# A Macaron kernel of six sublayers: D u, delta projections, the split of B and the output bias put elsewhere in its scan layer

### What is the reference?

```python
x_and_res = x @ in_proj_w.T + in_proj_b          # 256 + 256 features
x_b, res = jnp.split(x_and_res, [D_INNER], axis=-1)
xc = causal_conv(x_b, conv_w, 4 taps) + conv_b
x_b = silu(xc)                                   # called u below
x_dbl = x_b @ x_proj_w.T                         # 8 + 16 + 16 features
delta, b, c = jnp.split(x_dbl, [DT_RANK, DT_RANK + D_STATE], axis=-1)
delta = softplus(delta @ dt_proj_w.T + dt_proj_b)
a = -exp(A_log)
h_t = exp(delta_t * a) * h_(t-1) + delta_t * b_t * u_t     # for 16 states n
y_t = sum over n of h_t * c_t
y = (y + x_b * D_param) * silu(res)
return y @ out_proj_w.T + out_proj_b
```

### What does the change do?

Four things move, all in the scan layer.

1. **The output bias** (`out_bias`) is no longer added beside conv(1). GpSimd adds it for batch 0 between the first two dBu and the first hC, and for batch 1 after its last hC.
2. **The split of B** leaves GpSimd. TensorE subtracts the bf16 part from the projection in PSUM (`take_off`, with minus the identity in bf16 as weights), and ScalarE rounds the rest (`take_mid`, `take_lo`). At the opening ScalarE takes `take_xdbc(0)` and `take_hi(0)` ahead of the gate of chunk 3 and of u of chunk 2, and the first table change comes after those. decay(0) now stands behind the table changes. For batch 1 the chain lies in steps 1 to 5.
3. **The delta projections** of units 1, 2 and 3 go through `bk23`, the bank of B: unit 1 before the first B, unit 2 in step 7, unit 3 in step 11. B of step 8 and of step 12 waits for ScalarE's copy.
4. **D u** is added in the middle of a unit, one half of the columns at a time (`add_skip`), in steps 7 and 11 (13 and 15 in unit 0), and the first `add_state` of a unit starts the bank. ScalarE copies the sum of the unit before one step earlier (n = 3).

```diff
...
+        minusb = sb("minusb", [4 * NS, 4 * NS], BF16)
...
-                take_gate(act, c)
+                if c + 1 < NC:
+                    take_gate(act, c)
                 if 0 < c < NC - 1:
                     take_u(act, c - 1)
-            take_u(act, NC - 2)
 
...
-        z_of = [bk45, bk67, bk01, bk01]
+        z_of = [bk45, bk23, bk23, bk23]
         xp_of = [bk67, bk01]
...
-            return xnT, wmoe, wproj, wmoe, delta[:, i, :]
+            w = ysb if i == 1 else wmoe
+            return xnT, w, wproj, w, delta[:, i, :]
 
...
-            def split(b):
-                x3 = xdbc[b]
-                pool.wait_ge(m2["xdbc"], b + 1)
-                pool.wait_ge(m2["hi"], b + 1)
-                nc.gpsimd.tensor_tensor(x3[0:4 * NS, :], x3[0:4 * NS, :], s3[b][0:4 * NS, :], ALU.subtract
-                                        ).then_inc(m2["rest"], 1)
...
-            split(0)
+            def out_bias(b):
+                batch = x[:, b * L:(b + 1) * L].rearrange("p (t d) -> p t d", d=D)
+                nc.gpsimd.tensor_tensor(batch, batch, bop[:, :].rearrange("p (o d) -> p o d", o=1).to_broadcast([P, TPB, D]),
+                                        ALU.add).then_inc(m2["bias"], 1)
 
...
+                if k == 0:
+                    pool.wait_ge(m2["dBu"], 2)
+                    out_bias(0)
                 if k == STEPS - 1:
+                    out_bias(1)
                     break
...
-                if k == 7:
-                    split(1)
...
-                elif i == 3:
-                    pe.wait_ge(m2["zc"], 2)
+                elif i == 1:
+                    pe.wait_ge(m1["g"], NC * HV)
                 else:
-                    pe.wait_ge(m2["hi"], b + 1)
+                    k = 4 * i - 1
+                    pe.wait_ge(m2["dBu"], k - k // POOL_EVERY)
                 for r in range(CPB):
...
+            def take_off(b, n, part):
+                pe.wait_ge(part, b + 1)
+                for r in range(CPB):
+                    last = nc.tensor.matmul(xp_of[b][0:n, r * CH:(r + 1) * CH], minusb[0:n, 0:n],
+                                            s3[b][0:n, r * CH:(r + 1) * CH], start=False, stop=True,
+                                            skip_group_check=True)
+                last.then_inc(m2["rest"], 1)
+
             for r in range(CPB):
                 x_proj(0, r)
             dt_proj(0)
+            take_off(0, 4 * NS, m2["hi"])
             dt_proj(1)
             x_proj(1, 0)
+            take_off(0, 2 * NS, m2["mid"])
 
             def spread_B(k):
                 if k % POOL_EVERY == POOL_EVERY - 1:
                     return
                 b = UNITS[k // NS][0]
+                if k > 0:
+                    pe.wait_ge(m2["dBu"], k - k // POOL_EVERY)
                 if k == 0:
-                    pe.wait_ge(m1["g"], NC * HV)
-                else:
-                    pe.wait_ge(m2["dBu"], k - k // POOL_EVERY)
+                    pe.wait_ge(m2["zc"], 1)
+                elif k == 8 or k == 12:
+                    pe.wait_ge(m2["zc"], k // 4)
                 pe.wait_ge(m2["s3"], b + 1)
                 for r in range(CPB):
                     last = nc.tensor.matmul(bk23[:, r * CH:(r + 1) * CH], sel[:, k % NS, :],
                                             s3[b][:, r * CH:(r + 1) * CH], start=True, stop=True)
                 last.then_inc(m2["B"], 1)
 
-            def open_sum(i):
+            def add_skip(i, r):
                 b, h = UNITS[i]
-                if i > 0:
-                    pe.wait_ge(m2["y"], i)
-                else:
-                    pe.wait_ge(m2["zc"], 3)
-                for r in range(CPB):
-                    nc.tensor.matmul(bk01[:, r * CH:(r + 1) * CH], diagD[:, h, :],
-                                     u[:, h, b * L + r * CH:b * L + (r + 1) * CH],
-                                     start=True, stop=False, skip_group_check=True)
+                nc.tensor.matmul(bk01[:, r * CH:(r + 1) * CH], diagD[:, h, :],
+                                 u[:, h, b * L + r * CH:b * L + (r + 1) * CH],
+                                 start=False, stop=False, skip_group_check=True)
 
             def add_state(k):
                 if k == STEPS - 1:
                     pe.wait_ge(m2["hClast"], 1)
                 else:
                     pe.wait_ge(m2["hC"], k + 1)
+                if k == 0:
+                    pe.wait_ge(m2["s3"], B)
+                elif k % NS == 0:
+                    pe.wait_ge(m2["y"], k // NS)
                 for r in range(CPB):
                     last = nc.tensor.matmul(bk01[:, r * CH:(r + 1) * CH], ident[:, :], hC[k % 4][:, r * CH:(r + 1) * CH],
-                                            start=False, stop=(k % NS == NS - 1), skip_group_check=True)
+                                            start=(k % NS == 0), stop=(k % NS == NS - 1), skip_group_check=True)
                 last.then_inc(m2["sum"], 1)
 
             LAG = 4
 
-            def reduce_state(k):
-                if k % NS == 0:
-                    open_sum(k // NS)
-                add_state(k)
-
             for k in range(STEPS):
+                i, n = k // NS, k % NS
                 spread_B(k)
                 if k == 2:
                     x_proj(1, 1)
                 if k == LAG:
+                    take_off(1, 4 * NS, m2["hi"])
+                    take_off(1, 2 * NS, m2["mid"])
+                if k == LAG + 1:
+                    add_state(0)
+                if k == 7:
                     dt_proj(2)
+                if k == 11:
                     dt_proj(3)
-                if k >= LAG:
-                    reduce_state(k - LAG)
+                if k > LAG:
+                    add_state(k - LAG)
+                if n == (7 if i > 0 else 13):
+                    add_skip(i, 0)
+                if n == (11 if i > 0 else 15):
+                    add_skip(i, 1)
+
...
-                reduce_state(k)
+                add_state(k)
             out_proj(1)
 
         def ssm2_scalar(act):
@@ -1152,6 +1166,14 @@
 
             def take_hi(b):
                 nc.scalar.copy(s3[b][:, :], xp_of[b][0:KS3, :]).then_inc(m2["hi"], 1)
+
+            def take_mid(b):
+                act.wait_ge(m2["rest"], 2 * b + 1)
+                nc.scalar.copy(s3[b][0:4 * NS, :], xp_of[b][0:4 * NS, :]).then_inc(m2["mid"], 1)
+
+            def take_lo(b):
+                act.wait_ge(m2["rest"], 2 * b + 2)
+                nc.scalar.copy(s3[b][0:2 * NS, :], xp_of[b][0:2 * NS, :]).then_inc(m2["s3"], 1)
 
             def take_z(i):
                 act.wait_ge(m2["dt"], i + 1)
@@ -1176,8 +1198,10 @@
                 e, w, ln, t, z = soft_buffers(i)
                 act.wait_ge(m2["e"], i + 1)
                 if i == 1:
+                    act.wait_ge(m2["dt"], HV)
+                    act.wait_ge(c_out[0], 16)
+                if i == 2:
                     act.wait_ge(m2["dt"], len(UNITS))
-                    act.wait_ge(m2["s3"], B)
                     act.wait_ge(c_out[1], 16)
                 nc.scalar.activation(w[:, :], e[:, :], ACT.Identity, bias=1.0).then_inc(m2["w"], 1)
 
@@ -1190,9 +1214,7 @@
                 if i > 0:
                     act.wait_ge(m2["yg"], i)
                 else:
-                    act.wait_ge(m2["s3"], 1)
-                    act.wait_ge(c_out[0], 16)
-                    act.wait_ge(m2["dt"], 2)
+                    act.wait_ge(m2["delta"], 2)
                 nc.scalar.copy(ysb[:, :], bk01[:, :]).then_inc(m2["y"], 1)
 
             def decay(k):
@@ -1203,33 +1225,41 @@
                     act.wait_ge(m2["scan"], k - 1)
                 elif k == 0:
                     act.wait_ge(m2["s"], 1)
-                else:
-                    act.wait_ge(m2["zc"], 1)
                 nc.scalar.activation(dA[k % 2][:, :], delta[:, i, :], ACT.Exp,
                                      scale=aneg[:, h * NS + n:h * NS + n + 1]).then_inc(m2["dA"], 1)
 
-            nc.scalar.preload_act_table_set(table)
             take_xdbc(0)
             take_hi(0)
+            take_gate(act, NC - 1)
+            take_u(act, NC - 2)
+            nc.scalar.preload_act_table_set(table)
+            take_mid(0)
             soft_abs(0)
             soft_exp(0)
             soft_w(0)
+            take_lo(0)
             soft_ln(0)
             take_z(1)
-            decay(0)
             nc.scalar.preload_act_table(ACT.Silu)
             take_u(act, NC - 1)
             nc.scalar.preload_act_table_set(table)
+            decay(0)
             for k in range(1, STEPS):
                 i, n = k // NS, k % NS
                 decay(k)
+                if k == 1:
+                    take_xdbc(1)
                 if k == 2:
-                    take_xdbc(1)
                     take_hi(1)
                 if k == 3:
+                    take_mid(1)
+                if k == 4:
+                    take_lo(1)
+                if k == 6:
                     take_z(2)
+                if k == 10:
```

(8 more changed lines are left out.)

5 lines of the change are left out of this document (removed).

### What did one profiled run look like?

The page is one execution under the profiler, slowest core; times in us unless marked ns, Lnnn a source line. Parts: engine busy times, 40 slices in busy tenths (PEclk is TensorE's granted clock), DMA queues, the critical chain, the costliest instruction groups (busy, mean ns, idle before and its releaser), DMA issues.

```text
span 643.4 us, 10234 instructions
## 1 busy us (share of the span) xinstructions
PE 532.4 (83%) x3922; PEld 308.3 (48%) x3922; DVE 467.9 (73%) x902; ACT 261.4 (41%) x395; POOL 332.5 (52%) x249
## 2 busy tenths in 40 slices
...
DMA packets 12322, 42.74 MB, mean 66 GB/s; under 512 B 2857, under 2 KB 8754, under 8 KB 10226
## 3 DMA queue, kind: packets, MB, share of 16 engines
...
...
...
## 4 chain that ended last, share of the span: by engine, by line
PE 43%; issue 18%; POOL 16%; DVE 14%; ACT 6%; DMA 1%; POOLq 0%; ACTq 0%; DVEq 0%
POOL hC L1035 7%; PE bk L443 7%; PE bk L454 6%; DVE hst L952 5%; PE bk L667 5%; PE bk L653 4%; POOL dBu L1022 3%; PE bk L642 3%; PE bk L1108 3%; PE bk L1098 2%; POOL rows L411 2%; DVE rows L826 2%; PE bk L630 2%; PE bk L466 2%; PE bk L1066 2%
## 5 line engine op out<-in xcount | busy, mean ns | idle before, releaser
L1035 POOL TENSOR_TENSOR hC<-hst,rows 128x1024 f32<-128x1024 f32 x63 | 153.3, 2455 | 45.8 <-DVE hst L952 45.6
L1108 PE MATMUL bk<-hC,ident 128*128 128x512 f32 x256 | 139.7, 685 | 17.3 <-POOL hC L1035 17.2
L952 DVE TENSOR_TENSOR_SCAN hst<-bk,dBu 128x1024 f32<-128x1024 f32 x64 | 144.6, 2277 | 7.9 <-issue 6.1
L1208 ACT ACTIVATE bk<-delta,aneg 128x1024 f32<-128x1024 f32 x64 | 71.4, 1117 | 137.9 <-DVE hst L952 135.7
L1108 PEld LDWEIGHTS bk<-hC,ident 128*128 128x128 f32 x256 | 53.8, 219 | 84.3 <-issue 50.7
L286 POOL TENSOR_TENSOR veps<-mv,lneps 128x4 f32<-128x4 f32 x24 | 5.0, 208 | 169.8 <-DVE mv L258 169.8
L932 DVE TENSOR_TENSOR dBu<-bk,du 128x1024 f32<-128x1024 f32 x48 | 57.9, 1206 | 31.5 <-PE bk L1087 31.4
L540 DVE TENSOR_REDUCE smax<-bk 128x4 f32<-128x512 f32 x64 | 43.7, 683 | 26.6 <-PE bk L642 26.6
L503 ACT ACTIVATE rows<-bk 128x512 f32<-128x512 f32 x64 | 38.2, 597 | 57.2 <-PE bk L443 57.2
L1087 PE MATMUL bk<-s,sel 96*128 96x512 bf16 x96 | 31.4, 411 | 33.8 <-DVE dBu L932 33.8
L766 ACT COPY g<-bk 128x512 f32<-128x512 f32 x64 | 37.3, 583 | 51.7 <-PE bk L653 51.1
...
## 6 DMA issues: line engine op xcount, KB each, us to landing
...
```

What stands on the lines that cost most here:

```text
L952: nc.vector.tensor_tensor_scan(hst[k % 3][:, :], dA[k % 2][:, :], dBu[k % 3][:, :], 0.0, ALU.mult, ALU.add).then_inc(m2["scan"], 1)
L1035: nc.gpsimd.tensor_tensor(hC[k % 4][:, :], hst[k % 3][:, :], crep[:, k % 12, :], ALU.mult).then_inc(m2["hC"], 1)
L1108: last = nc.tensor.matmul(bk01[:, r * CH:(r + 1) * CH], ident[:, :], hC[k % 4][:, r * CH:(r + 1) * CH], start=False, stop=(k % NS == NS - ...
L1208: nc.scalar.activation(dA[k % 2][:, :], delta[:, i, :], ACT.Exp, scale=aneg[:, h * NS + n:h * NS + n + 1]).then_inc(m2["dA"], 1)
```

### How long did it take before?

| | us |
|---|---|
| median of 3 runs | 643.41 (640.92 to 643.46) |
| the profiled execution's own time | 645.17 |
| its span in the trace | 643.4 |
| busy: PE / DVE / POOL / ACT | 532.4 / 467.9 / 332.5 / 261.4 |

### Faster or slower?

Change in run time: -4.3%.

The changed kernel takes 614.95 us (median of 4 runs, 612.73 to 616.64), the kernel before 642.54 us beside it (4 runs, 640.92 to 643.46): a ratio of 0.957 with an interval of 0.954 to 0.961. The profiled execution took 616.64 us, its span in the trace is 614.9. The forecast was 614.1, in a range of 607 to 623.

The account below looks back on a forecast made before the run. VectorE was taken to bound the scans, GpSimd close behind, with long waits to win. Terms -4.5 - 11.3 - 14.0 + 0.5 = -29.3 on the profiled 645.17 give 615.9; the median lies 1.76 lower: 614.1 us, range 607 to 623.

Parts of the forecast that it names:

- The opening: Up to the first scan: bias gone from conv(1) and new order start that scan earlier, -4.5 us (-2.6 to -6.2).
- Unit 0: First unit of scans: VectorE loses 5.9 us in waits instead of 17.2, -11.3 (-7.5 to -14.5).
- losses of 0.75, 3.2, 0.4 and 1.5: Remaining us lost: scan 2 late, stall before B(6), dt_proj(2) in B's bank, softplus beside a busy GpSimd.
- the first wait: VectorE's 11.04 us: goes because dt_proj(2), dt_proj(3) and D u no longer stand in step 4.
- the second: VectorE's 6.11 us wait: goes because GpSimd has no split of batch 1 and w(1) no longer waits for it.
- Unit starts: Where units 1 to 3 begin: VectorE's wait falls from 5.66 to 1.0 us each, -14.0 in all (-8 to -17).
- The end: After GpSimd's last hC: the bias of batch 1 can delay later work, +0.5 us taken, bounds nothing to 2.5.
- Rival (c): At the end, batch 1's bias gets ahead of VectorE's last hC, making it 2.5 us later: 616.5 us; chance 0.10.
- (a): TensorE's clock stays low where it stands on the chain, so gains are smaller: 624 us; chance 0.18.
- (b): TensorE's clock stays high, with shorter gaps everywhere: -37, 607 us; chance 0.14.
- (d): TensorE at 1.2 GHz through the scans makes the kernel slower: +38, 681 us; chance 0.03.
- (e): New order leaves waits as long; only the opening and the long wait for the split go: -12, 632 us; chance 0.04.

Follow-up runs that it names:

- bias_alone: The kernel before the change, with only the output bias moved to its two new places: 640.17 us, ratio 0.996 to the kernel before.
- bias_back: The changed kernel with the output bias back beside conv(1): 618.74 us, ratio 0.961 to the kernel before.
- dt_step4: The changed kernel with both delta projections of batch 1 back in step 4: 621.70 us, ratio 0.968 to the kernel before.
- split_pool: The changed kernel with the split of B back on GpSimd, for batch 1 at step 7: 619.21 us, ratio 0.964 to the kernel before.
- skip_at_start: The changed kernel with D u of units 1 to 3 back at the unit's start, the copy staying early: 619.47 us, ratio 0.964 to the kernel before.
- copy_late: The changed kernel with ScalarE's copy of the sum one step later again (n = 4): 622.59 us, ratio 0.968 to the kernel before.
- bias_behind: The changed kernel with GpSimd's bias of batch 1 waiting for VectorE's last hC: 609.95 us, ratio 0.949 to the kernel before.

### Why was the prediction right?

| term | forecast | traces |
|---|---|---|
| conv(1) to the first scan | -4.5 (-2.6 to -6.2) | -4.9 |
| first scan to step 20: unit 0 and one unit start | -11.3 - 4.7 = -16.0 | -16.7 |
| steps 20 to 52: two unit starts | -9.3 | -10.35 |
| the end, bias of batch 1 | +0.5 (0 to 2.5) | +2.3 |
| sum | -29.3 | -29.6 |

Two things make this sum good to look at: the terms are right one by one, and the one that isn't (+1.8 at the end) is balanced by the units, which do a little better. The profiled executions differ by 28.5 only because conv(1) began 1.1 later in the one of after. That the median came within 0.9 of the forecast is luck in part: the time ahead of conv(1) alone scatters by over 6 us between kernels, and the opening by 1.3.

**The opening: right, with its mechanism.** The steps were a full clock for x_proj's second half and dt_proj(0), a fall behind it, lo at 321.3, the first scan 7.9 behind. The trace has 1.98 for dt_proj(0), the fall inside dt_proj(1), lo at 321.93 with conv(1) 1.1 later than in the kernel before, and 8.15 from there. What the prediction did not say is that its parts don't add: bias_alone and bias_back show that the bias gives 2.2 to 3.5 more with the new order than without, with x_proj and the first projection at 3.74 and 3.77 instead of 1.80 and 1.98. The new order for its part gave nothing that is clear of the scatter. Why the clock falls in the opening, and why 1.3 us earlier in some executions, stays open.

**Unit 0: right.** Forecast were losses of 0.75, 3.2, 0.4 and 1.5 from softplus (two instructions, 0.8 each): measured 1.17, 2.08, 0.37 and 1.4 in one instruction. dt_step4 confirms the cause of the first wait by bringing 9.30 of it back. For the second, the prediction had w(1) behind the split, as the earlier trace rows show it in the kernel before. No run puts w(1) back behind the split of batch 1, so this cause rests on those rows alone. split_pool shows something else: GpSimd's split in the new order costs 6.3 through a 9.25 us instruction of VectorE.

**Unit starts: right.** 1.0 each was taken, and 0.93, 0 and 0.92 came; units are 55.9 and 56.4 us long for 56.6. The first add ran at half clock at two starts of three (3.56, 3.25) and at the full clock at the other (1.95); the forecast had waits of up to 1.4 and of 0 for these cases. skip_at_start and copy_late show that neither move does it alone: with the one undone the wait is 2.65, with the other 3.1 to 3.6.

**The end: the step that failed.** The prediction took 0.5 and gave the case that the bias gets ahead of VectorE's last hC 0.10, on the argument that where softplus met a row of GpSimd instructions, its 2.02 showed one wait and not two. One such row was read as the rule. bias_alone_look, bias_behind and bias_back each show the 2.3, present with the bias right behind the hC row and gone without. Rival (c) did come true, with the 2.3 for its 2.5; it didn't move the time out of the forecast's own range.

**Rivals (a), (b), (d) and (e)** fell by the trace: (b) by the 0.50 from 316 to 319 and the adds of 3.56 and 3.25, (a) and (d) by the 0.99 from 400 to 410 and the waits of 0 to 0.93, (e) by the short waits at the unit starts.
